# Alignment, attention and experts on one core: placing moved into attention's first batch, one mask product per head, an unscaled last router and earlier low halves

## The diff under test

Batches 4 to 7 are placed, added and measured within the heads of batch 0, with one add of both row halves each, and their scales follow at the ends of batch 0 and the start of batch 1. The two mask products of a head become one over both column ranges. In the last batch the router's transposes read the rows before they are scaled: the weights `wrn` hold the norm's weights and the logits are multiplied by the row scale afterwards. The first expert's weights are fetched in batch 1 and its low halves made in three parts, one each in GpSimd's steps of batches 1 to 3; the second expert's low halves are made before GpSimd's first pass.

```diff
+        PLACED = {3: 4, 6: 5, 9: 6, 11: 7}
+        AT_PLACED = {5: 4, 7: 5, 10: 6, 12: 7}
+        ADDED = {6: 4, 8: 5, 11: 6, 13: 7}
...
-        EARLY = 6
+        EARLY = 4
...
-                if b == 0:
-                    pool.wait_ge(s_x1, 2 * B)
+                if b == 1:
+                    pool.wait_ge(s_r2, len(JOINT))
                     pool.wait_ge(s_bT, 1)
                     fetch(0)
                     fetch(1)
                     high(0)
-                    low(0)
...
+                if 1 <= b <= 3:
+                    low(0, (b - 1,))
...
             high(1)
+            low(1)
...
-                if e + 1 < NE:
+                if e and e + 1 < NE:
                     low(e + 1)
...
+                    if b == 0 and h == 15:
+                        deviations(2)
+                    if b == 1 and h == 1:
+                        scales(2)
...
+            def late(b):
+                m = slot("xp", b)
+                pe.wait_ge(s_pm, b + 1)
+                for u in range(2):
+                    last = pe.matmul(m[:, u, :], Pm[:, b, u * P:(u + 1) * P], C[:, b, :], start=True, stop=True)
+                last.then_inc(s_mp, 1)
...
-                    pe.wait_ge(s_hn, b + 1)
+                    if b < B - 1:
+                        pe.wait_ge(s_hn, b + 1)
+                    else:
+                        read_out(pe, "y", b)
...
-                            w, n = (wide(wr[:, c, :]), P) if b < B - 1 else (wr[:, c, :], NE)
+                            w, n = (wide(wr[:, c, :]), P) if b < B - 1 else (wrn[:, c, :], NE)
...
-                for u in range(2):
+                for u in (1, 0):
                     n = P * (u + 1)
                     pe.matmul(f[:, u * P:u * P + n], QT[:, q, h // 2, u * P:(u + 1) * P],
-                              KZ[:, 2 * q + h % 2, grp, 0:n], start=True, stop=False)
-                    last = pe.matmul(f[:, 2 * u * P:(2 * u + 1) * P], identr[:, :], maskr[:, :], start=False, stop=True)
-                last.then_inc(s_sc, 1)
+                              KZ[:, 2 * q + h % 2, grp, 0:n], start=(u == 1), stop=False)
+                pe.matmul(f.rearrange("p (k s) -> p k s", k=4)[:, 0:3:2, :], identr[:, :],
+                          maskr[:, :].unsqueeze(1).to_broadcast([P, 2, P]), start=False, stop=True).then_inc(s_sc, 1)
...
+            def add_late(b):
+                k = number["xp", b]
+                dve.wait_ge(s_mp, k + 1)
+                dve.tensor_tensor(X[:, 2 * b:2 * b + 2, :], X[:, 2 * b:2 * b + 2, :], M[k % 2][:, :, :], ALU.add).then_inc(s_mf[k % 2], 1)
+                read_out(dve, "xp", b)
+                for u in range(2 * b, 2 * b + 2):
+                    last = dve.bn_stats(st[:, u, :], X[:, u, :])
+                link(last)
...
-            place(6)
-            place(7)
             for name in PREP:
                 prep(name, 0)
-                if name == "qkv1":
-                    add_x(6)
-                    add_x(7)
-                    spread(2)
-                    mean_square(2)
-                    row_scale(2)
...
+                    if b == 0 and h in PLACED:
+                        place(PLACED[h])
+                    if b == 0 and h in ADDED:
+                        add_late(ADDED[h])
+                    if b == 0 and h == 14:
+                        spread(2)
```

More of the change, by code:

```diff
@@ L190, in xattn_moe_kernel @@
         n2w = sb("n2w", [P, D])
+        n2c = sb("n2c", [P, 2])
+        wrn = sb("wrn", [P, 2, NE])
+        nj = sb("nj", [P, P])
         cos = sb("cos", [P, 2, D // 2])
@@ L370, in xattn_moe_kernel @@
                     number[AT_PREP[h], b + 1] = len(number)
+                if b == 0 and h in AT_PLACED:
+                    number["xp", AT_PLACED[h]] = len(number)
                 if h in AT_POST and b >= 1 and (AT_POST[h] != "rk" or b - 1 in ROUTED):
@@ L582, in high, with low @@
                     pool.dma_start(wsplit[e % 2][:, 0, o].rearrange("p (c n) -> p c n", c=c), w).then_inc(s_hiw[k], 16)
-            def low(e):
+            def low(e, part=(0, 1, 2)):
                 made = 6 + 4 * (e - 1) if e else 0
-                for k in range(2 if e else 3):
+                for k in part[0:2] if e else part:
                     n = 3 * e + k
@@ L736, in deviations, with scales @@
                 act.activation(rs[:, lo:hi], sd[:, lo:hi], ACT.Exp, scale=-0.5).then_inc(s_sq2, 1)
+            def scales(k):
+                lo, hi = 2 * JOINT[k][0], 2 * JOINT[k][1]
                 act.wait_ge(s_st2, 2 * k + 2)
@@ L742, in _ @@
             deviations(0)
+            scales(0)
             deviations(1)
+            scales(1)
             act.wait_ge(s_w, 16 * NW)
@@ L831, in _ @@
                 prep(name, 0)
-                if name == "qkv1":
-                    deviations(2)
-            act.wait_ge(s_x1, 2 * B)
+            act.wait_ge(s_x1, 2 * EARLY)
             act.dma_start(b3b[:, :, :], A["b3"].partition_broadcast(P)).then_inc(s_b, 16)
@@ L997, in post @@
                 elif name == "ht":
-                    pe.wait_ge(s_hn, b + 1)
+                    if b < B - 1:
+                        pe.wait_ge(s_hn, b + 1)
+                    else:
+                        read_out(pe, "y", b)
                     for c in range(2):
                         for u in range(2):
-                            last = pe.transpose(m[:, c, u * P:(u + 1) * P], ROW[:, b % 4, u, c * P:(c + 1) * P], ident[:, :])
+                            row = ROW[:, b % 4, u, c * P:(c + 1) * P] if b < B - 1 else Z[:, z, u, c * P:(c + 1) * P]
+                            last = pe.transpose(m[:, c, u * P:(u + 1) * P], row, ident[:, :])
                 elif name == "lg":
@@ L1039, in turn @@
                 else:
-                    pe.wait_ge(s_x1, 2 * B)
+                    pe.wait_ge(s_x1, 2 * EARLY)
                 f = flat(PTp[g % 2])
@@ L1065, in _ @@
                 prep(name, 0)
-                if name == "qkv1":
-                    for b in range(EARLY, B):
-                        placed(b)
             for b in range(B + 1):
@@ L1079, in _ @@
                         prep(AT_PREP[h], b + 1)
+                    if b == 0 and h in AT_PLACED:
+                        late(AT_PLACED[h])
                     if h in AT_POST and b >= 1 and (AT_POST[h], b - 1) in number:
@@ L1250, in add_x @@
                     dve.tensor_tensor(X[:, 2 * b + u, :], X[:, 2 * b + u, :], XP[b % 2][:, u, :], ALU.add).then_inc(s_x1, 1)
+            def add_late(b):
[6 more added lines that the diff above has]
+                link(last)
             def spread(k):
                 lo, hi = 2 * JOINT[k][0], 2 * JOINT[k][1]
[L1254 to L1257, removed]
+                if k < 2:
+                    dve.wait_ge(s_x1, hi)
+                    for u in range(lo, hi):
+                        last = dve.bn_stats(st[:, u, :], X[:, u, :])
+                    link(last)
                 for u in range(lo, hi):
@@ L1284, in _ @@
             spread(1)
-            place(4)
-            place(5)
             mean_square(1)
-            add_x(4)
             row_scale(1)
-            add_x(5)
             dve.wait_ge(s_w, 16 * NW)
@@ L1294, in _ @@
             dve.wait_ge(s_kz, 1)
+            for c in range(2):
+                last = dve.scalar_tensor_tensor(nj[:, :], n2w[:, c * P:(c + 1) * P], 1.0, ident[:, :], ALU.mult, ALU.mult,
+                                                accum_out=n2c[:, c:c + 1])
+                link(last)
+            for c in range(2):
+                dve.tensor_scalar(wrn[:, c, :], wr[:, c, :], n2c[:, c:c + 1], None, ALU.mult)
             dve.tensor_copy(maskr[:, :], mask[:, :])
@@ L1373, in post @@
                     l3 = flat(m).rearrange("p (u e) -> p u e", u=4)[:, 0:2, 0:NE]
-                    ins = dve.tensor_tensor(lg[:, k:k + 2, :], l3, rbias[:, :].unsqueeze(1).to_broadcast([P, 2, NE]), ALU.add)
+                    if b < B - 1:
+                        ins = dve.tensor_tensor(lg[:, k:k + 2, :], l3, rbias[:, :].unsqueeze(1).to_broadcast([P, 2, NE]), ALU.add)
+                    else:
+                        for u in range(2):
+                            ins = dve.scalar_tensor_tensor(lg[:, k + u, :], l3[:, u, :], r3[:, u:u + 1], rbias[:, :], ALU.mult, ALU.add)
                     ins.then_inc(free, 1)
@@ L1468, in _ @@
                         maxima(g)
+                    if b == 0 and h in PLACED:
[4 more added lines that the diff above has]
+                        spread(2)
+                    if b == 1 and h == 0:
+                        mean_square(2)
+                    if b == 1 and h == 2:
+                        row_scale(2)
                     if h in LATE_PREP and b + 1 < B:
```

## The computation

```python
x = x + xattn(ctx_1024, layernorm(x))       # x: 8 x 256 x 256, ctx: 8 x 120 x 256
x = x + ffn(layernorm(x), ...)

# xattn, one batch: dynamic time warping of the 120 context rows on the 256 rows of x
D = pairwise_euclidean(small, large); R = dtw_cost(D)
i_idx, j_idx, valid = backtrack(R, T1, T2)
expanded = zeros(T_large, d).at[j_idx].add(small[i_idx] * valid)

# ffn
h = x + attention(rms_norm(x, norm1_w), Wq, Wk, Wv, Wo)   # rope, 16 heads of 16, 4 groups, causal
h = h + moe(rms_norm(h, norm2_w), ...)
# moe: logits = x @ router_w + router_b; top 2 of 8 experts, softmax of the two
#   e: (silu(x @ W1[e] + b1[e]) * (x @ W2[e] + b2[e])) @ W3[e] + b3[e], hidden width 1024
```

## Where the time went without the edit

| what | before |
|---|---|
| median of 3 runs | 910.75 us |
| profiled execution, its span | 912.1 us, 910.4 us |
| mean granted TensorE clock, share of full speed | 0.868 |
| PE matmul busy | 625.7 us (69%) |
| VectorE busy | 537.1 us (59%) |
| ScalarE busy | 344.3 us (38%) |
| GpSimd busy | 358.6 us (39%) |
| between the output sums of batches 1 and 2 (297.80 to 332.20 us) | PE 27.59, DVE 26.41, ACT 23.91, POOL 15.94 us busy of 34.40 |
| between those of batches 2 and 3 (332.20 to 363.70 us) | PE 26.08, DVE 22.19, ACT 23.43, POOL 8.05 us busy of 31.50 |

### Profiler output for the unedited kernel

How to read it: one execution, slowest core, us unless ns; L and a number is a source line. 1 busy time by engine, 2 the same in 40 slices (tenths; PEclk the granted TensorE clock), 3 DMA queues, 4 the chain that set the end, 5 groups by cost and what they waited for, 6 DMA issues and landing times. The chain is left out here.

```text
span 910.4 us, 16161 instructions
## 1 busy us (share of the span) xinstructions
PE 625.7 (69%) x5046; PEld 565.3 (62%) x5046; DVE 537.1 (59%) x1786; ACT 344.3 (38%) x1137; POOL 358.6 (39%) x431
## 2 busy tenths in 40 slices
PE   5200000256788788788774699799999799999994
PEld 4200000135676666666653598789898799999994
DVE  6288869896676876776763145355445444444542
ACT  4200000015677767767651133233333233333331
POOL 6810000066530550540311448674857722326431
PEclk9755555587899999999985699999999899999998
DMA  5921110009200010110100739939579932212221
GB/s 145 53 51 31 26 27 2 12 0 326 91 13 2 25 48 1 36 37 12 43 31 29 203 106 300 297 74 264 169 168 288 277 60 35 35 23 58 47 31 15
DMA packets 63931, 79.49 MB, mean 87 GB/s; under 512 B 22976, under 2 KB 52480, under 8 KB 63744
## 3 DMA queue, kind: packets, MB, share of 16 engines
q0 software_dynamic: 28160, 60.72, 24.5%
q1 hardware_dynamic: 30848, 16.45, 8.9%
q10 hardware_dynamic: 4864, 1.60, 0.7%
HBM read 62.41 MB, written 15.30 MB: 85 GB/s over the span
## 5 line engine op out<-in xcount | busy, mean ns | idle before, releaser
L1107 PE MATMUL bank<-KZ,wsplit 128*128 128x256 f32 x1920 | 249.5, 283 | 17.8 <-POOL wsplit L595 16.3
L1107 PEld LDWEIGHTS bank<-KZ,wsplit 128*128 128x128 f32 x1920 | 237.9, 193 | 19.5 <-issue 19.5
L1515 DVE SCALAR_TENSOR_TENSOR bank<-bank,b2T,X 128x256 f32<-128x256 f32 x160 | 78.8, 493 | 185.3 <-ACT X L868 185.3
L868 ACT ACTIVATE X<-bank,b1T 128x256 f32<-128x256 f32 x160 | 75.9, 474 | 249.8 <-PE bank L1107 247.9
L1122 PE MATMUL bank<-wsplit,QT 128*128 128x256 f32 x960 | 138.8, 284 | 8.8 <-DVE QT L1500 8.8
L1122 PEld LDWEIGHTS bank<-wsplit,QT 128*128 128x128 f32 x960 | 121.5, 188 | 17.4 <-DVE QT L1500 10.3
L913 PE MATMUL bank<-CE,rowin 8*120 8x15 f32 x2 | 0.6, 366 | 139.4 <-DVE align L1220 139.4
L1043 PE MATMUL bank<-ident,attention 128*128 128x128 f32 x384 | 67.6, 286 | 41.5 <-DVE attention L1445 21.3
L913 PEld LDWEIGHTS bank<-CE,rowin 8*120 8x120 f32 x2 | 0.5, 292 | 139.6 <-DVE align L1220 139.6
L595 POOL TENSOR_TENSOR wsplit<-raw,wsplit 128x1024 fp32r<-128x1024 f32 x34 | 80.3, 2381 | 10.4 <-DMA wsplit<-in_W 6.8
L1030 PE MATMUL bank<-KZ,QT 128*128 128x128 f32 (+1 forms) x256 | 80.7, 341 | 4.7 <-ACT KZ L785 4.7
(11 more groups left out here) (231 smaller groups left out, 1151.7 us busy)
## 6 DMA issues: line engine op xcount, KB each, us to landing
raw<-in_W POOLq DMA_DIRECT2D x24, 1024.0 KB, 6.5
wsplit<-in_W POOLq DMA_DIRECT2D x24, 1024.0 KB, 9.6
X<-expert_rows SPq DMA_DIRECT2D x21, 256.0 KB, 2.7
expert_rows<-padrow SPq DMA_DIRECT2D x8, 260.0 KB, 2.4
X<-in_x SPq DMA_DIRECT2D x8, 256.0 KB, 4.7
out<-X SPq DMA_DIRECT2D x8, 256.0 KB, 2.1
align<-cum_cost SPq DMA_DIRECT2D x15, 72.0 KB
cum_cost<-align ACTq DMA_DIRECT2D x64, 8.0 KB
```

The costliest lines, as they stand in the source:

```text
L868: act.activation(silu[:, f % 2, :], HB[f % 3][:, 0, :], ACT.Silu, bias=b1T[:, e, f:f + 1]).then_inc(s_silu, 1)
L1107: last = pe.matmul(HB[f % 3][:, j, :], w[:, c, o], x[:, c, :], start=(c == 0 and k == 0), stop=(c == 1 and k == 2))
L1515: dve.scalar_tensor_tensor(HB[f % 3][:, 0, :], HB[f % 3][:, 1, :], b2T[:, e, f:f + 1], silu[:, f % 2, :], ALU.add, ALU.mult).then_inc(s_hb, 1)
```

## Measured

Slower: a run takes 1.4% more time than it did.

| | before | changed |
|---|---|---|
| median | 910.86 us | 922.38 us |
| ratio, with its 95% interval | 1 | 1.0137 [1.0094, 1.0179] |
| span of the profiled execution | 910.4 us | 917.1 us |
| mean granted TensorE clock | 0.868 | 0.858 |

The change made the kernel 1.4% slower. The page after: the first line, part 1 and two lines of part 2.

A forecast was written before the change was run, and what follows sets the result against it. The prediction took the kernel, where the change acts, as a chain of stages with different limits. It summed 910.75 - 9.5 + 3 - 4 - 2 - 1.5 = 896.75 and predicted 896.5 us, range 887 to 905.

The forecast's parts named there:

- The front: Before attention's first scores: moving the last two batches' adds and statistics and the early placements into batch 0 saves 9.5 us.
- Batch 0: First attention batch: takes back about 8 us of VectorE work, part of it delaying row maxima, costing 3 us.
- The scores: Mask products in attention's heads: one for two drops a weight load and a start per head, 4 us off.
- The tail: Last router: its transposes no longer wait for ScalarE's scale and VectorE's scaling, 2 us off.
- The experts: Second expert's 1.24 us wait for low halves goes and the third's shrinks a little, 1.5 us off.
- The way to slower that the prediction named: GpSimd's late first-tile signal delays the next rows' load; with late weights TensorE stalls some 5 us; kernel about 912 us.

## Afterwards

### Why the prediction was wrong

The prediction was 896.5 us, faster by 1.6%; measured were 922.4, slower by 1.4%. Of the 26 us between them, 20 lie in batches 1 to 7, where 4 us were to be saved and 15.9 were lost, and 6.5 in the experts. Front, batch 0 and tail together gave 8.9 us, with 8.5 forecast.

**The step that failed: the move of the first expert's low halves had no term in the sum.** GpSimd makes these halves in six subtractions of 2.4 us. Before, they ran in the first heads of batch 0; the change puts them in three pairs, right behind the output sums of batches 0 to 2. There VectorE scales the same batch's rows, in two instructions with two inputs in SBUF. Beside GpSimd's subtractions, which read SBUF too, each took 2.42 us on the mean, where 0.48 is usual. VectorE works in order (beside the first pair it began nothing else from 255.38 to 260.06 us), so the next head's row maxima, the exponentials and TensorE's work came to a stand behind them, and the granted clock fell to 0.50. Batches 1 to 3 took 111.17 us in place of 97.36, a loss of 13.8 us.

With the subtractions alone moved to heads 0 to 2, where VectorE mostly reads PSUM, the scalings took 0.49 us each, those batches 99.24 us, and the kernel 908.59 us, the time of before (1.0003). The cause is thus shown for 11.9 of the 13.8 us. The other 1.9 lie in batch 2, where the clock fell behind the routing of rows with the subtractions moved, too. The Trainium skill has a rule for GpSimd and VectorE ("SBUF — State Buffer", section "Who interferes with whom"): a VectorE instruction with two SBUF inputs contends with a GpSimd instruction that reads SBUF, and the pair of ports is locked for a whole instruction. The trace agrees: 4.75 us of scaling beside 4.82 us of subtracting.

The profile of before had shown such a collision. In batch 0 a cast from SBUF to SBUF, which takes 0.29 us on the mean in batches 1 to 3, took 2.38 us while GpSimd subtracted, and TensorE waited 3.36 us behind it. Timeline of before, then the groups of VectorE over output sums 0 to 3 of before:

```profile
227.16 4.70 POOL L595 TENSOR_TENSOR wsplit<-raw,wsplit 128x1024 fp32r<-128x1024 f32 x2 [0.47 <-DMA raw<-in_W]
227.25 2.38 DVE L1331 CAST KS<-KS 128x256 fp32r<-128x256 f32 x1
...
230.25 0.87 PE L1043 MATMUL bank<-ident,attention 128*128 128x128 f32 x3 [3.36 <-DVE attention L1445]
```

```profile
L1368 DVE SCALAR_TENSOR_TENSOR attention<-attention,r,n2w 128x256 f32<-128x256 f32 x6 | 2.6, 480 | 0.5 <-ACT r L801 0.5
...
L1331 DVE CAST KS<-KS 128x256 fp32r<-128x256 f32 x6 | 1.8, 294 | 0.2
```

The prediction did not ask what VectorE does in the microseconds into which the halves move, and it gave batch 0 no credit for losing them.

**The front: right.** The last placements and statistics ahead of the first scores were to give 9.5 us. From the last alignment product to the first scores 8.1 were measured; the 6.56 us wait of TensorE is gone.

**Batch 0: the number came near by luck.** The placing taken into it was to cost 3 us; the stretch grew by 2.2. But with the two mask products put back alone it took 49.72 us, 0.3 less than before: the growth is the single mask product's, which was forecast as a saving. The stretch of before also held the subtractions, which this one no longer does, so what the placing costs there is about what the subtractions had cost.

**The scores: wrong.** One mask product in place of two was to take 4 us off, as a weight load less in each head. A batch without a fall of the clock takes 31.35 us, before 31.47: the weight load that goes was not what a head waits for. Instead the clock fell behind the routing (mean 0.91 in batch 4, 1.00 before), and batch 4 took 37.14 us for 34.38. With two products put back alone it took 34.39 at a clock of 1.00, and the kernel 919.2 us. The link is not strict: in the run with the low halves moved, two products and the small tiles behind all others, the clock fell behind the routing in batch 2 all the same and cost 3 us.

**The tail: right.** The last router's transposes, no longer waiting for the scaled rows, were to give 2 us; measured were 3.0 from the last output sum to the first expert product.

**The experts: wrong.** The second expert's low halves, made earlier, were to give 1.5 us; the experts took 5.0 us longer. The 1.24 us wait at the second expert did go, and all waits for low halves fell by 3.8 us; GpSimd's later signal delayed two row loads, 1.8 us. But each step of 18 products took 2.14 us for 2.09, which the prediction had no term for. The change allocates 584 bytes of small tiles a partition ahead of others; put behind all of them, with every address as before, the step was 2.09 again and the experts 3.8 us shorter. The kernel then took 916.53 us, 1.0096 [1.0064, 1.0128] of before; the time alone doesn't separate this from the changed kernel's 1.0137, the steps and the experts' stretch do.

The way to slower that the prediction named, GpSimd's late signal to the first tile, came true with 1.8 us instead of 5; it was not the cause. With the low halves, the mask and the tiles set back, the kernel takes 904.08 us, 0.9936 [0.9909, 0.9964] of before: the rest of the change does help, by 5.2 us, with 3.3 to 8.3 in the interval. Front, batch 0, tail and experts had promised 10 together (9.5 - 3 + 2 + 1.5).

### What to carry to other kernels

Before work is moved on GpSimd, list what VectorE does in those same microseconds. Where GpSimd reads SBUF and VectorE has two SBUF inputs, or, like the cast here, goes from SBUF to SBUF, VectorE's instruction can last as long as GpSimd's, and everything behind it in order waits too. Long GpSimd instructions belong beside stretches in which VectorE reads PSUM. Where a new small tile is needed in a tuned kernel, allocate it last, and compare a steady inner step before and after.

### What the runs showed of the hardware

- The addresses of tiles move TensorE's rate at full clock: 2.07 and 2.11 us in turn for 18 products of 256 columns, or 2.14 us always, with only 584 bytes of other tiles between. The experts took 404.1 to 404.7 us in three profiles with the small tiles ahead and 400.7 and 400.9 in two with them behind. All tiles behind the new ones moved, among them the split rows and the hidden halves that the products read; which of them matters was not tried.
- A stall of VectorE is paid in full, though VectorE is not busy all the time. The held scalings account for 11.6 us, and 11.9 came back with them, although before VectorE waited some 15 us for TensorE's scores in the same stretch. In the first collision 2.6 us of TensorE's own wait for the scaling went with a granted clock of 0.50 and then 0.65 in two stretches of 4 us.
- Merging two products into one with the same columns can cost clock. Between output sums 3 and 4, which hold a routing, the clock was 1.00 in all three profiles with two mask products a head and 0.91 in all three with one. In batch 2, with the low halves over heads 0 to 2, it was 0.91 with either.
